# Vision tower with a routed mixture of experts: choice of experts in one pass, gate products with tokens on partitions, and a fourth pair of tiles turned inside the scan

**Trace summary.** How to read it: one execution, slowest core, us unless ns; L and a number is a source line. 1 busy time by engine, 2 the same in 40 slices (tenths; PEclk the granted TensorE clock), 3 DMA queues, 4 the chain that set the end, 5 groups by cost and what they waited for, 6 DMA issues and landing times.

```text
span 561.2 us, 7928 instructions
## 1 busy us (share of the span) xinstructions
PE 483.6 (86%) x2619; PEld 334.2 (60%) x2619; DVE 470.6 (84%) x755; ACT 290.7 (52%) x558; POOL 228.7 (41%) x195
## 2 busy tenths in 40 slices
PE   7678997878889798787676898879799999999996
PEld 6443443433425344343221465878699999999996
DVE  2759999999999999999999976789967776776774
ACT  1566777577675686656964056443233332333330
POOL 0424534545344454444486854226322222222222
PEclk9897898999979999999656799999999999999999
DMA  8137092670925709058095010006040301204001
GB/s 297 67 82 194 24 267 53 144 197 16 261 63 143 197 16 241 18 137 225 16 230 116 1 45 5 0 7 167 1 103 9 90 18 34 67 8 99 10 8 36
DMA packets 26945, 52.08 MB, mean 93 GB/s; under 512 B 7057, under 2 KB 16784, under 8 KB 26914
## 3 DMA queue, kind: packets, MB, share of 16 engines
q1 hardware_dynamic: 25986, 51.36, 36.0%
q10 hardware_dynamic: 928, 0.33, 0.2%
HBM read 47.93 MB, written 3.67 MB: 92 GB/s over the span
## 4 chain that ended last, share of the span: by engine, by line
PE 43%; DVE 31%; issue 16%; ACT 4%; DMA 2%; SPq 1%; DVEq 1%; POOL 1%; POOLq 0%
PE psum L683 20%; DVE ch L1143 8%; DVE v L1111 7%; PE psum L717 7%; DVE h L1131 3%; PE psum L445 3%; DVE prod L1328 2%; PE psum L523 2%; PE psum L482 2%; PE psum L607 2%; DMA abar<-lnd_rows 2%; DVE dl L1096 1%; DVE xa L1344 1%; SPq L330 1%; DVE xl L1340 1%
## 5 line engine op out<-in xcount | busy, mean ns | idle before, releaser
L939 POOL TENSOR_TENSOR vsum<-v 128x888 f32<-128x888 f32 x63 | 108.1, 1715 | 147.5 <-DVE h L1131 137.2
L1131 DVE TENSOR_TENSOR_SCAN h<-abar,vsum 128x888 f32<-128x888 f32 x64 | 136.6, 2134 | 6.2
L744 ACT ACTIVATE abar<-abar,decay_bias 128x288 f32<-128x288 f32 x186 | 85.2, 526 | 48.0 <-DMA abar<-lnd_rows 47.8
L744 ACT ACTIVATE h<-psum,bias_sb 128x384 f32<-128x384 f32 (+1 forms) x84 | 48.7, 580 | 103.4 <-PE psum L683 103.4
L1328 DVE SCALAR_TENSOR_TENSOR prod<-psum,bias_sb,h 128x384 f32<-128x384 f32 (+1 forms) x84 | 51.4, 612 | 38.3 <-ACT h L744 38.1
L482 PE MATMUL psum<-u,spread 32*128 32x288 f32 x384 | 54.6, 502 | 30.1 <-DVE v L1111 15.6
L1111 DVE TENSOR_TENSOR v<-psum,b_rows 128x864 f32<-128x864 f32 x64 | 66.2, 1035 | 4.0 <-PE psum L482 3.5
L1143 DVE TENSOR_TENSOR ch<-h,psum 128x864 f32<-128x864 f32 x64 | 66.7, 1042 | 1.0 <-PE psum L499 0.8
L683 PE MATMUL psum<-h_hi,w_hi 128*128 128x384 f32 (+1 forms) x168 | 59.2, 352 | 5.2 <-DVE prod L1328 5.1
L482 PEld LDWEIGHTS psum<-u,spread 32*128 32x128 f32 x384 | 21.7, 202 | 65.3 <-DVE v L1111 36.9
L445 PE MATMUL psum<-patch_sb,w_tok_sb 128*128 128x296 f32 x192 | 60.0, 437 | 0.0
(11 more groups left out here) (202 smaller groups left out, 825.4 us busy)
## 6 DMA issues: line engine op xcount, KB each, us to landing
abar<-lnd_rows SPq DMA_DIRECT2D x62, 444.0 KB, 8.5
patch_sb<-in_patches_dram SPq DMA_DIRECT2D x7, 888.0 KB, 11.6
res_low<-comb_rows_out SPq DMA_DIRECT2D x3, 864.0 KB, 5.9
res_high<-comb_rows_out SPq DMA_DIRECT2D x3, 864.0 KB, 6.7
lnd_rows<-lnd SPq DMA_DIRECT2D x48, 37.0 KB
out_dram<-ot SPq DMA_DIRECT2D x18, 96.0 KB, 1.7
raw_low<-in_w_low_dram SPq DMA_DIRECT2D x2, 576.0 KB, 7.7
raw_tail<-in_w_tail_dram SPq DMA_DIRECT2D x2, 576.0 KB, 9.0
```

Of the source, the lines that this page charges most:

```text
L744: i = nc.scalar.activation(out, in_, f, **kw)
L939: nc.gpsimd.tensor_tensor(vsum[:, m % 2], v[:, m % 2, 0:3 * W], v[:, m % 2, 1:3 * W + 1], ALU.add).then_inc(s_vs, 1)
L1131: V.tensor_tensor_scan(f3(h[:, :, :]), f3(abar[:, m % AB]), vsum[:, m % 2], 0.0, ALU.mult, ALU.add).then_inc(s_h, 1)
```

**Old kernel.**

| | us |
|---|---|
| median of 3 runs | 567.06 (566.36 to 567.18) |
| profiled execution, its own time | 562.98 |
| its span | 561.2 |
| TensorE busy / VectorE busy / ScalarE busy / GpSimd busy | 483.6 / 470.6 / 290.7 / 228.7 |
| last octet's result copied out | 326.41 |
| first matmul of the experts | 350.37 |
| TensorE busy in each 5 us from 360 to 410 | 3.42, 4.07, 2.68, 5.00, 4.37, 4.93, 5.00, 4.04, 3.86, 3.18 |
| TensorE busy from 410 to 540 | all of it |

**Computes.**

```python
h = tok(x)                                            # patches @ W + b + pos_emb
h = layernorm(h + scan(h))                            # 16 states for each of 192 channels, 36 steps
# ffn
scores = softmax(xt @ gate_w.T)                       # [2304, 8]
s = scores + gate_b
sg = s.reshape(T, 4, 2)
keep = the 2 groups with the largest sums             # lower index first on ties
s = where(keep, s, -inf)
idx = top_k(s, 2);  w = scores[idx]
combine[t, idx] = w
per_expert = swiglu((xt @ W1 + B1) * (xt @ W3 + B3)) @ W2 + B2      # for each of 8 experts
out = layernorm(h + sum_e combine[t, e] * per_expert[t, e] + shared(xt))
```

**Patch.** The choice runs once over all 18 tiles, between the chunks of block 0, and begins with `scores` after chunk 0 instead of before it. The weights are turned at chunk (0, 6), (1, 0) and (1, 1) instead of (0, 4) and twice (1, 4). The outputs of block 0 come after chunks 3, 5 and 6 of block 1. The gate products have the tokens as the stationary operand (10 matmuls of 8 columns for a pair) and write token-major logits directly, so the copy on ScalarE and the turning are gone; the last pair's product stands behind the first chunk's matmuls. Four pairs are turned to tokens within the last octet instead of three; the first of them uses PSUM bank 6.

```diff
-EARLY = 3
+EARLY, RING = 4, 3
+TOKEN_BANKS = (6, 0, 1, 2)
-TURNS = {(0, 4): ((0, 6),), (1, 4): ((6, 14), (14, 18))}
+TURNS = {(0, 6): ((0, 6),), (1, 0): ((6, 14),), (1, 1): ((14, 18),)}
-OUT_AFTER = (2, 4, 6)
+OUT_AFTER = {b: (3, 5, 6) if b == 1 else (2, 4, 6) for b in range(1, BLOCKS)}
...
             def to_tokens(b):
-                if b < EARLY:
+                if b == 0:
+                    pe.wait_ge(s_cu, OCTS)
+                elif b < EARLY:
                     pe.wait_ge(s_v, OCTS * STEPS)
...
             def logits_product(b):
                 pe.wait_ge(s_hout, CREDIT + 2 * (b + 1))
-                if b:
-                    pe.wait_ge(s_lgs, b)
-                cols = slice(b * MW, (b + 1) * MW)
-                for i, (part, w) in enumerate(((h_hi, 0), (h_hi, 1), (h_lo, 0), (h_tail, 2), (h_tail, 3))):
-                    mm = nc.tensor.matmul(psum[0:EXPERTS, 6, 0:MW], gate_r[:, w, :], part[:, cols], start=(i == 0),
-                                          stop=(i == 4))
-                mm.then_inc(s_lg, 1)
-
-            def logits_turned(b):
-                pe.wait_ge(s_lgs, b + 1)
                 for t in range(b * MT, (b + 1) * MT):
-                    mm = nc.tensor.transpose(psum[:, 7, t * EXPERTS:(t + 1) * EXPERTS],
-                                             logits[:, t * 128:(t + 1) * 128], id_sb[0:EXPERTS, 0:EXPERTS])
+                    cols = slice(t * 128, (t + 1) * 128)
+                    for i, (part, w) in enumerate(((h_hi, 0), (h_hi, 1), (h_lo, 0), (h_tail, 2), (h_tail, 3))):
+                        mm = nc.tensor.matmul(psum[:, 7, t * EXPERTS:(t + 1) * EXPERTS], part[:, cols],
+                                              gate_r[:, w, :], start=(i == 0), stop=(i == 4))
                 mm.then_inc(s_gl, 1)
...
                 if b >= 1:
                     logits_product(b - 1)
-                if b >= 2:
-                    logits_turned(b - 2)
-            logits_product(PAIRS - 1)
-            for b in (PAIRS - 2, PAIRS - 1):
-                logits_turned(b)
...
                     for own in range(2):
                         hidden(b, c, own)
+                    if b == 0 and c == 0:
+                        logits_product(PAIRS - 1)
                     for first, last in TURNS.get((b, c), ()):
                         combine_turned(first, last)
...
-            def logits_out(b):
-                act.wait_ge(s_lg, b + 1)
-                fn(logits[:, b * MW:(b + 1) * MW], psum[0:EXPERTS, 6, 0:MW], ACT.Copy, s_lgs)
...
-            ahead, rest = slice(0, FIRST), slice(FIRST, TILES)
-            scores()
+            ahead = slice(0, TILES)
             dve.wait_ge(s_bias_in, 16 * (CH + 2 * GRP))
             for b in range(BLOCKS):
                 for c in range(CH):
                     chunk(b, c)
                     if (b, c) == (0, 0):
+                        scores()
+                    if (b, c) == (0, 1):
                         probabilities()
-                    if (b, c) == (0, 1):
+                    if (b, c) == (0, 2):
                         group_ranks(ahead)
                         masked(ahead)
-                    if (b, c) == (0, 2):
+                    if (b, c) == (0, 3):
                         pick(ahead, 0)
-                    if (b, c) == (0, 3):
+                    if (b, c) == (0, 4):
                         pick(ahead, 1)
+                    if (b, c) == (0, 5):
                         combined(ahead)
-                    if (b, c) == (0, 5):
-                        group_ranks(rest)
-                    if (b, c) == (0, 6):
-                        masked(rest)
-                    if (b, c) == (1, 1):
-                        pick(rest, 0)
-                    if (b, c) == (1, 2):
-                        pick(rest, 1)
-                    if (b, c) == (1, 3):
-                        combined(rest)
```

More of the change, by code:

```diff
@@ L71 @@
 SLOTS = unit_slots()
-OUT_AFTER = (2, 4, 6)
+OUT_AFTER = {b: (3, 5, 6) if b == 1 else (2, 4, 6) for b in range(1, BLOCKS)}
 LAST_FREED = BLOCKS * CH * 2 - 2
 def out_tile(b, c):
-    return (b - 1) * BLOCK + OUT_AFTER.index(c)
+    return (b - 1) * BLOCK + OUT_AFTER[b].index(c)
 def out_bank(t):
@@ L206, in vit_tower @@
         hn = sb("hn", [128, EARLY, MT, D + D1])
-        tail_hi = sb("tail_hi", [128, EARLY, MW], F32R)
+        tail_hi = sb("tail_hi", [128, RING, MW], F32R)
         w2_sb = sb("w2_sb", [128, CH, D])
@@ L224, in vit_tower @@
         last = sb("last", [128, TILES])
-        logits = sb("logits", [EXPERTS, TOKENS])
         comb = sb("comb", T8)
@@ L260, in vit_tower @@
         s_raw, s_whi, s_wlo = sem("raw_weights_in"), sem("weights_hi"), sem("weights_lo")
-        s_gate, s_lg, s_lgs = sem("gate_weights_split"), sem("logits_product"), sem("logits_copied")
+        s_gate = sem("gate_weights_split")
         s_ones, s_bias_in = sem("constant_rows_set"), sem("expert_biases_in")
@@ L536, in to_tokens @@
                     cols, off = slice((b * MT + k) * 128, (b * MT + k + 1) * 128), k * MW
-                    nc.tensor.transpose(psum[:, b % EARLY, off:off + D0], res_low[:, cols], id_sb[:, :])
+                    nc.tensor.transpose(psum[:, TOKEN_BANKS[b % EARLY], off:off + D0], res_low[:, cols], id_sb[:, :])
                     for at in (off + D0, off + D):
-                        mm = nc.tensor.transpose(psum[:, b % EARLY, at:at + D1], res_high[0:D1, cols],
+                        mm = nc.tensor.transpose(psum[:, TOKEN_BANKS[b % EARLY], at:at + D1], res_high[0:D1, cols],
                                                  id_sb[0:D1, 0:D1])
@@ L544, in to_channels @@
                 pe.wait_ge(s_norm, b + 1)
-                if b < EARLY:
+                if b < RING:
                     pe.wait_ge(s_res, CREDIT + 2 * OCTS)
                 else:
-                    pe.wait_ge(s_hout, CREDIT + 2 * (b - EARLY + 1))
+                    pe.wait_ge(s_hout, CREDIT + 2 * (b - RING + 1))
                 for k in range(2 * MT):
-                    mm = nc.tensor.transpose(psum[:, 3 + b % EARLY, k * 128:(k + 1) * 128],
+                    mm = nc.tensor.transpose(psum[:, 3 + b % RING, k * 128:(k + 1) * 128],
                                              hn[:, b % EARLY, k % MT, k // MT * 128:(k // MT + 1) * 128], id_sb[:, :])
@@ L689, in combine_turned @@
                 free_slot(owner)
-                pe.wait_ge(s_comb, 1 if first == 0 else 2)
+                pe.wait_ge(s_comb, 1)
                 for i, t in enumerate(range(first, last)):
@@ L726, in _ @@
                         hidden(b, c, own)
+                    if b == 0 and c == 0:
+                        logits_product(PAIRS - 1)
                     for first, last in TURNS.get((b, c), ()):
                         combine_turned(first, last)
-                    if b == 1 and c == 2:
+                    if b == 1 and c == 3:
                         pe.wait_ge(s_w2b, 16 * len(W2_PARTS))
-                    if b and c in OUT_AFTER:
+                    if b and c in OUT_AFTER[b]:
                         residual(out_tile(b, c))
@@ L868, in norm @@
                     own = dict(scale=rstd[:, b, k:k + 1], bias=nmr[:, b, k:k + 1])
-                    i = fn(hn[:, b % EARLY, k, :], psum[:, b % EARLY, k * MW:(k + 1) * MW], ACT.Identity, None, **own)
+                    i = fn(hn[:, b % EARLY, k, :], psum[:, TOKEN_BANKS[b % EARLY], k * MW:(k + 1) * MW], ACT.Identity, None, **own)
                 i.then_inc(s_norm, 1)
@@ L874, in leading @@
                 act.wait_ge(s_htr, b + 1)
[L875 to L878, removed]
-            def logits_out(b):
-                act.wait_ge(s_lg, b + 1)
-                fn(logits[:, b * MW:(b + 1) * MW], psum[0:EXPERTS, 6, 0:MW], ACT.Copy, s_lgs)
+                if b >= RING:
+                    act.wait_ge(s_hout, CREDIT + 2 * (b - RING + 1))
+                fn(h_hi[:, cols], psum[:, 3 + b % RING, 0:MW], ACT.Copy, s_hcopy)
+                fn(tail_hi[:, b % RING, :], psum[:, 3 + b % RING, MW:2 * MW], ACT.Copy, s_hcopy)
             act.wait_ge(s_res, CREDIT + OCTS * 2)
@@ L888, in _ @@
                     leading(b - 1)
-                if b >= 2:
-                    logits_out(b - 2)
             leading(PAIRS - 1)
-            for b in (PAIRS - 2, PAIRS - 1):
-                logits_out(b)
             def own_h3(b, c, own):
@@ L1036, in _ @@
             nc.gpsimd.memset(comb_rows[:, :], 1.0).then_inc(s_ones, 1)
-            pool.wait_ge(s_gl, PAIRS)
+            pool.wait_ge(s_rtr, CREDIT + PAIRS)
+            pool.wait_ge(s_nmr, PAIRS)
             for par in range(2):
@@ L1232, in statistics @@
                 for k in range(MT):
-                    V.bn_stats(st6[:, b, k, :], psum[:, b % EARLY, k * MW:k * MW + D]).then_inc(s_ln, 1)
+                    V.bn_stats(st6[:, b, k, :], psum[:, TOKEN_BANKS[b % EARLY], k * MW:k * MW + D]).then_inc(s_ln, 1)
                 dve.wait_ge(s_idle, CREDIT + b)
@@ L1245, in second_parts @@
```

(18 more changed lines are left out.)

**Effect.** Change in run time: +0.93%.

The changed kernel takes 572.46 us (median of 4 runs, 571.96 to 573.39) against 566.71 us before: 0.9% slower, ratio 1.0093 (95% interval 1.0052 to 1.0133), where 562.5 us were forecast. The profiled executions have spans of 571.1 and 561.2 us.

| stretch, us | before | after |
|---|---|---|
| start to the last octet's copy | 326.41 | 326.84 |
| that copy to the first expert matmul | 23.96 | 31.46 |
| first expert matmul to the end | 210.83 | 212.80 |

A forecast was written before the change was run, and what follows sets the result against it. It took a serial chain to bound the stretch between scan and experts, and VectorE the experts up to 410 us. About 2.3, 1.5 and perhaps 0.7 us saved, together 4.5, with experts net zero, gave 562.5 us, range 559.0 to 566.5.

The forecast's parts named there:

- 4.5 us gained between scan and experts: Between scan and experts: about 2.3 us, about 1.5 us and perhaps 0.7 us, together 4.5 us off the path.
- the gate products only as a saving: Before the experts: last gate product moved behind the first expert chunk and copies of the logits dropped, about 1.5 us saved.
- one serial chain: Between scan and experts: VectorE, GpSimd, ScalarE, TensorE, VectorE work in series, completing two pairs every 4.68 us.
- Taking a pair out of the stretch: Between scan and experts: one pair fewer in the serial chain, about 2.3 us saved.
- The turning added to the last octet: In the scan's last octet: added TensorE work, partly in idle time, counted as nothing.
- The experts, put at zero: In the experts: cheaper single pass against later shares and a VectorE gap, net zero.
- one pass is cheaper: In the experts on VectorE: one pass over 18 tiles beats two; 0.26 us on 96 elements, only 0.36 on 192.
- the shares came late: In the experts: shares of the first six tiles ready 33 us after the experts began, against 22.8 us before.
- the exponential between the chunks: In the experts: ScalarE's exponential with its 1.28 us table load delays the next copy, idling VectorE 2 to 3 us.
- TensorE idled: In the experts: the sum of TensorE's idle time stays near 9.4 us of the 50 us from 360.
- the first turning of the weights: In the experts: TensorE waits longer at this turning and hardly later; no size given for this wait.
- The way that the prediction named to the other side: In the experts: gap and late shares delay the first output too, idle time grows 7 us, 569.5 us; slower 0.13.

**Why the prediction was wrong.**

It forecast 562.5 us with 4.5 us gained between scan and experts and nothing in the experts. Measured were 572.5 us: the stretch between scan and experts grew from 24.0 to 31.5 us, the experts from 210.8 to 212.8 us.

**Main cause: the new form of the gate products halves TensorE's clock in this stretch.** From 335.4 us to the first expert matmul at 358.3 us TensorE is busy without a break at a granted clock of 0.51, where the kernel before has 1.00 in its stretch. At the full clock the ten matmuls of a pair take 1.21 us, at half 2.22 us, and a pair with its turnings 4.62 us, where the kernel before finishes a pair in 2.34 us. Before the clock fell, between 335.4 and 335.6 us, TensorE had done the new products of one pair, ten weight loads with 8 columns each, among short turnings, and begun those of the second. With the old products put back and the rest of the change kept the clock stayed at 1.00 and the kernel took 563.12 us (ratio to before 0.9898); the new products alone in the kernel before brought the clock to 0.50 and the time to 579.73 us (ratio 1.0183). With the change as it is and the same ten loads for a pair, but 128 streamed columns each (the 8 gate weights read 16 times over), the clock stayed at 1.00, the stretch took 21.9 us instead of 31.5 and the kernel 564.55 us. So 9.6 us of the stretch belong to the half clock, and about 2 us more to the first 20 expert matmuls, which still run into it (5.80 us against 3.69). Why the narrow products bring the clock down while TensorE is busy without a break, the runs don't show.

The Trainium skill ("TensorE: Matmul & The Clock Gate", section "What's actually happening") says that the gate lets through either half of the pulses or all of them. The traces agree: 1.00 and 0.50 in whole stretches, and 0.51 or 0.60 only where a stretch holds both.

**The step that failed.** The prediction entered the gate products only as a saving: the copies of the logits go, the last product moves behind the first chunk, 1.5 us. It set no TensorE time, and no change of the clock, for what replaces them, and treated the stretch as one serial chain in which TensorE has only the turnings and, at the end, the last product. In its place the runs showed TensorE as the limit: the stretch grew by 7.5 us, and 9.6 us of its 31.5 were the half clock. The chain was the last to end before, but TensorE stood right behind it: in the kernel before it was busy for all of the 4.68 us that two pairs took. With four early pairs and the old products it needed 2.23 us a pair against the chain's 2.34, with the new ones 2.62 us, even at the full clock. So any work added to it, or a slower clock, became the new limit. Nor did the end of the stretch get free of a product: right ahead of the first expert matmul now stands that of the last but one pair, 1.33 us in the kernel with 128 columns, where the last product, its copy and its turning had taken 1.49.

**Taking a pair out of the stretch** was to give 2.3 us. That it shortens the stretch is right: with three early pairs instead of four, and the rest of the change kept, the clock fell all the same, the stretch took 33.9 us instead of 31.5, and the kernel 575.10 us. But these 2.5 us were measured at half the clock, with TensorE as the limit. At the full clock the fourth pair with the old products gained 1.45 us, and the whole change with 128-column products 2.1 us of the 4.5. With four pairs ready the limit passes from the chain to TensorE and, for the last pairs, to ScalarE. The turning added to the last octet, put at nothing, can't be told from the spread: the scan's result was copied out at 326.48 us with three early pairs and at 326.84 with four, while two traces of the kernel before differ there by 3.5 us.

**The experts, put at zero,** came out near zero at the full clock: with the old gate products they took 210.5 and 210.6 us in two traces, against 210.8 and 212.4 us in two of the kernel before. Most steps were right: one pass is cheaper (an operation on 288 elements took 0.46 us, against 0.26 and 0.36 us for the two passes of 96 and 192), the shares came late (35.9 us after the experts began, and 33.7 with the old products put back; forecast 33), and the exponential between the chunks left VectorE idle for 2.78 us (forecast 2 to 3). TensorE idled 8.3 us of 50 us instead of 9.4. One step missed: TensorE was to wait longer at the first turning of the weights, but waited 1.24 us there against 2.32. Its longer idle time lay ahead of the turning, in four waits for VectorE's products (5.7 us).

**The way that the prediction named to the other side,** with 569.5 us, was late shares that keep TensorE waiting at the first output and 7 us more idle time in the experts. The time did end on that side, but the idle time did not grow, and the wait at the first output was 1.27 us; the loss came from where the gain was forecast.

**The measured sum.** The two profiled executions differ by 9.9 us, 7.5 in the stretch, 2.0 in the experts and 0.4 in the scan; the medians differ by 5.75 us. The first profiled execution of the kernel before was near its fastest: traced again at 568.07 us, it had the same stretch (23.98 us) but a scan 3.5 us longer and experts 1.6 us longer. What moves the scan's end from run to run was not tried; over the 11 runs of the kernel before, the longer ones show by and large the lower mean granted clock (0.94 in the run of 563.06 us, 0.909 in that of 570.72). In the trace of the kernel with 128-column products the scan ended 3.7 us later than in that of the changed kernel, so their spans differ by 8.3 us and not by the whole loss of stretch and experts.

**What to carry to other kernels.**

When a product is turned round so that the wide operand becomes the stationary one, look not only at the copy that goes but at the matmuls and weight loads that come, and at the clock that they leave behind: 8-column products looked cheaper than the copy that they replaced and cost some 11 us here, in the stretch and the first expert matmuls. Reading the 8 weights 16 times over, for 0.05 us in ten matmuls, kept the clock full. Look at the granted clock beside the busy share: TensorE was 100% busy in the stretch at half its clock. And before an engine's work is rearranged off the chain, look at how much slack the engine next in line has in that very stretch.

**What the runs showed of the hardware.**

- TensorE's clock fell to 0.50 and stayed there for more than 20 us while the engine was busy without a break (22.90 of 22.90 us, 108 matmuls recorded, the gate products with 8 columns each). It came back within the first expert matmuls, which stream 384 columns each. With 128 columns in the same gate products it never fell in this stretch.
- Streaming 128 columns instead of 8 cost almost nothing at the same clock: ten matmuls with their loads took 1.26 us instead of 1.21, so the streamed columns don't set their pace. That the loads do is likely, but no run changed the loads alone.
- The Trainium skill ("Perfetto Trace Analysis", section "Identifying the Most-Contended Engine") calls matmul busy time a poor measure of how close TensorE is to its limit. The traces agree: the kernel with 128-column products shows TensorE busy for 21.94 of 22.08 us at the full clock, the changed one 22.90 of 22.90 us at half of it.
